# Statistics of the feed-forward's first two chunks of x, at other places in VectorE's order

## The edit

The statistics of the feed-forward's first chunk of x (four tiles) stood in one block ahead of pass 60. Now one tile's `bn_stats` stands ahead of each of the passes 57, 58, 59 and 60, and the moments of the four ahead of pass 61. The statistics and moments of the second chunk, which stood between the low parts of weight groups 1 and 2, now stand behind the low part of group 8, the last of down's weights. No instruction's shape changes and none is added or left out but for repeated waits.

```diff
             for m_ in range(MACROS - 1):
-                if m_ == MACROS - 4:
+                if MACROS - 3 - TB <= m_ < MACROS - 3:
                     dve.wait_ge(x1_done, 2 * FCHUNK // CHUNK)
-                    first_statistics(0)
+                    ffn_tile_statistics(nc.vector, lambda tile: ffn_tiles(x_res, 0, tile), ffn, "x", m_ - (MACROS - 3 - TB),
+                                        ffn["x_chain"])
+                if m_ == MACROS - 3:
+                    ffn_moments(nc.vector, ffn, "x", range(TB), ffn["x_chain"], 0, ffn["x_var_done"], EPS)
                 macro(m_)
...
             weight_lo(0, 1)
-            first_statistics(1)
             y_statistics(CHUNKS - 2)
             weight_lo(2, 3)
...
             weight_lo(8)
+            first_statistics(1)
             output_lo(MACROS - 1)
```

## What the kernel has to compute

```python
# x: (2, 2048, 256) float32; 16 heads of 64; band |i - j| <= 64; scores outside the band are 0
def _layernorm(x, axis=-1, eps=1e-05):
    m = jnp.mean(x, axis=axis, keepdims=True)
    v = jnp.var(x, axis=axis, keepdims=True)
    return (x - m) / jnp.sqrt(v + eps)

def attn(x):
    Q, K, V = heads(x @ Wq + bq), heads(x @ Wk + bk), heads(x @ Wv + bv)
    scores = jnp.einsum('bhid,bhjd->bhij', Q, K)
    p = jax.nn.softmax(jnp.where(band, scores, 0.0), axis=-1)
    return merge(p @ V) @ Wo + bo

def ffn(x):                       # integer weights times 1/127; hidden 768
    h = jax.nn.silu(x @ wg.T) * (x @ wu.T)
    return h @ wd.T

x = x + _layernorm(attn(_layernorm(x)))
x = x + _layernorm(ffn(_layernorm(x)))
```

## Baseline

| what | before |
| --- | --- |
| time, median of 3 runs | 957.69 us (957.66 to 957.74) |
| profiled execution: its own time | 961.05 us |
| profiled execution: span | 959.3 us |
| TensorE matmul busy | 923.4 us (96%) |
| VectorE busy | 765.4 us (80%) |
| ScalarE busy | 586.1 us (61%) |
| GpSimd busy | 411.0 us (43%) |
| granted TensorE clock, mean | 0.994 |

### One profiled run, no edit

One profiled execution on the slowest core, in us unless ns is written; L12 is line 12 of the kernel. 1 busy time (PEld: TensorE's weight loads), 2 busy tenths in 40 slices (PEclk: granted clock), 3 DMA queues, 4 the chain that ended last, 5 costly groups with the idle time before them and its releaser, 6 DMA issues. The chain is left out here.

```text
span 959.3 us, 23220 instructions
## 1 busy us (share of the span) xinstructions
PE 923.4 (96%) x8023; PEld 808.9 (84%) x8023; DVE 765.4 (80%) x2873; ACT 586.1 (61%) x1836; POOL 411.0 (43%) x782
## 2 busy tenths in 40 slices
PE   4899999999999999999999999999999998999997
PEld 3478898989898989898888989898988886888896
DVE  4856878787878787878879787878787887888876
ACT  3246667675756666757676666666675776544543
POOL 3513444443535354444353534444444444335433
PEclk9999999999999999999999999999999999999999
DMA  9100000000000000000000000000000030000101
GB/s 324 47 1 4 5 1 2 1 2 2 2 1 2 2 2 1 2 2 2 2 2 1 1 2 2 2 2 2 2 2 1 2 100 1 23 24 30 38 23 45
DMA packets 12812, 17.02 MB, mean 18 GB/s; under 512 B 588, under 2 KB 11493, under 8 KB 12696
## 3 DMA queue, kind: packets, MB, share of 16 engines
q1 hardware_dynamic: 11992, 13.35, 4.1%
q10 hardware_dynamic: 704, 2.17, 0.6%
HBM read 11.22 MB, written 4.19 MB: 16 GB/s over the span
## 5 line engine op out<-in xcount | busy, mean ns | idle before, releaser
L1339 POOL TENSOR_SCALAR s<-s,neg_em,inv 128x256 f32<-128x256 f32 x512 | 277.9, 556 | 0.1
L926 ACT ACTIVATE s<-s,neg_m 128x256 f32<-128x256 f32 x512 | 254.4, 501 | 0.0
L1121 DVE CUSTOM_DVE_ANT_0 s<-ps_st,masks 128x256 f32<-128x256 f32 x512 | 186.2, 420 | 0.6 <-issue 0.6
L1336 POOL TENSOR_TENSOR r<-em,inv 128x12 f32<-128x12 f32 x128 | 27.1, 212 | 355.9 <-DVE inv L1153 355.9
L663 PE MATMUL ps_st<-ident,s 128*128 128x128 f32 x1024 | 134.8, 275 | 3.9 <-DVE m L1121 2.6
L924 ACT ACTIVATE em<-neg_m 128x4 f32<-128x4 f32 x128 | 26.6, 208 | 175.6 <-DVE neg_m L1126 175.6
L699 PE MATMUL ps_row<-pt,v 128*64 128x128 f32 (+1 forms) x1536 | 125.3, 312 | 0.7 <-DVE ot_lo L1139 0.7
L663 PEld LDWEIGHTS ps_st<-ident,s 128*128 128x128 f32 x1024 | 113.0, 141 | 14.0 <-issue 7.7
L1133 DVE COPY pt<-ps_st 128x512 f32<-128x512 f32 x128 | 87.5, 684 | 36.8 <-PE ps_st L663 34.9
L699 PEld LDWEIGHTS ps_row<-pt,v 128*64 128x64 f32 x1536 | 91.5, 137 | 27.7 <-issue 1.0
L926 ACT ACTIVATION_READ_ACCUMULATOR s<-s,neg_m 128x1 f32 x512 | 98.5, 192 | 0.0
(11 more groups left out here) (258 smaller groups left out, 2364.2 us busy)
## 6 DMA issues: line engine op xcount, KB each, us to landing
x_res<-in_x SPq DMA_DIRECT2D x8, 512.0 KB, 10.3
out<-f_y SPq DMA_DIRECT2D x14, 256.0 KB, 2.1
raw_k<-in_wk ACTq DMA_DIRECT2D x1, 1024.0 KB, 9.0
raw_v<-in_wv SPq DMA_DIRECT2D x1, 1024.0 KB, 10.3
raw_q<-in_wq ACTq DMA_DIRECT2D x1, 1024.0 KB, 11.9
raw_o<-in_wo SPq DMA_DIRECT2D x1, 1024.0 KB, 10.4
f_int_gate<-in_w_gate SPq DMA_DIRECT2D x1, 768.0 KB, 4.6
f_int_up<-in_w_up SPq DMA_DIRECT2D x1, 768.0 KB, 7.8
```

The lines of the kernel that those rows point to most:

```text
L926: last = nc.scalar.activation(s[:, slot, u, :], s[:, slot, u, :], ACT.Exp, bias=neg_m[:, slot, u:u + 1], accum_out=total[:, slot, u:u + 1])
L1121: nc.vector.tensor_tensor_reduce(out=s[:, slot, u, :], in0=ps_st[k % 2][h][:, tile * WIN:(tile + 1) * WIN], in1=masks[:, at:at + WIN], sca ...
L1339: last = nc.gpsimd.tensor_scalar(s[:, slot, u, :], s[:, slot, u, :], neg_em[:, slot, u:u + 1], inv[:, slot, u:u + 1], ALU.add, ALU.mult)
```

## Timing with the edit

The kernel needs nearly the same time, 0.27% less.

| what | before | after |
| --- | --- | --- |
| time, median of 21 runs each | 958.59 us | 955.85 us |
| ratio, 95% interval | | 0.9973 (0.9965 to 0.9981) |
| profiled execution, span | 959.3 us | 953.6 us |

The ratio is 2.6 us of 958.6 (1.8 to 3.4). The two spans differ by 5.7 us, and that is not the change: TensorE comes to pass 57, ahead of which no instruction is changed, 3.51 us earlier in the trace after. The next two fences show, of before and then of after, the timeline of one matmul of the start-up, where 1.53 us of it already stand in the wait.

The account below looks back on a forecast made before the run. The prediction took TensorE to bound the kernel, so that only its idle stretches can give time back. From 957.7 us it took 1.4 behind the last pass and 0.3 around pass 60, rounded to 955.9 us, range 955.1 to 957.0.

Parts of the forecast that it names:

- the term of 1.4 us: Behind the last pass: moving the second chunk's statistics and moments away saves 1.4 us of TensorE's 1.71 us of waits.
- Pass 60 and its neighbours: Passes 57 to 61: up to 0.66 us back in 60, 0.2 paid in 57 and 58 each; net about 0.3.
- The new place: Ahead of the last output's low part: VectorE's idle 2.72 us has room for the 2.0 us put there.
- The other side: Passes 57 to 62 pay every delay in full (1.6 us), another wait takes the gain: near 959.7 us; slower 0.05.

## Looking back

### Why the prediction was right, and where its sum was off

The forecast was 955.9 us and 955.85 us was measured. The absolute figure flatters the steps: the kernel before took 957.69 us in the runs that the forecast started from and 958.59 us in the runs beside the changed kernel, so the gain forecast was 1.8 us against 2.6 measured (1.8 to 3.4). By its chances the forecast held a change within 0.2% to be likelier (0.53) than a larger gain (0.42); the gain measured is 0.27%.

**The main cause.** The second chunk's statistics and moments, 2.0 us of VectorE, held up two chains behind the last attention pass, and the change frees both. (The forecast had them right ahead of the low part for which TensorE waits; the attention output's own statistics stand between the two, and they are where the second chain begins.) With that move alone the kernel took 956.01 us, a ratio of 0.9977, and the stretch from the first weight transposes to the feed-forward's first matmul went from 21.68 to 19.74 us. One chain runs through VectorE's low part of a weight group to TensorE's next weight transposes, which waited 1.23 us. The other runs through the attention output's own statistics to GpSimd's power and, because GpSimd works in order, to its scaling of the last two pairs of heads, for which TensorE waited 0.48 us. With only the second chain made early, by putting the chunk's statistics behind the attention output's, the stretch got 0.49 us shorter. With the low part made early and GpSimd's power left at about its old time the first wait went and 1.82 us of waits for GpSimd replaced it: no gain at all (a ratio of 1.0013, 1.0000 to 1.0027). So the low part's wait of 1.23 us could be cashed only because GpSimd's power came 2.0 us earlier too.

**The step that was mis-sized.** The forecast counted 1.4 us for this stretch, because it held that the output projection behind the weight transposes needs the output part just being split, so that it could start only some 0.9 us earlier. It does not: the trace after has that projection's first matmul at 790.70, while the low part it was said to need runs from 790.59 to 791.28. The program shows the same: the second group of the last output projection waits for the output of pass 61, and the part being split there is that of pass 62. In the trace before, that low part ran from 795.43 to 796.11 and the projection began at 796.04: close together, which looked like a dependency, though the projection began 0.07 us too early for one. Counted from the first weight transposes, the projection now begins at 6.34 us (790.70 less 784.36) instead of 7.75 (796.04 less 788.29), 1.41 us earlier and not 0.9. With TensorE's wait for GpSimd gone as well, the term of 1.4 us measured 1.90 in the traces.

**Pass 60 and its neighbours.** Forecast: 0.66 us back in pass 60, 0.2 us paid in each of passes 57 and 58, the moments in pass 61 mostly hidden, net 0.3. With this part alone the trace from pass 57 to the weight transposes is 0.49 us shorter, and in the whole change 0.42; the kernel with this part alone took a ratio of 0.9994 (0.9985 to 1.0003), by which a gain of this size cannot be told from none. The size held in the traces, the shares did not quite: pass 57's wait of 0.20 us was made up within the pass, most of pass 58's 0.40 us stayed, and pass 61's 0.79 us came back in full. The last was hidden by another cause than the forecast's, which was that VectorE would arrive earlier. Measured against TensorE it came later: at pass 61's first masks VectorE led the trace before by 3.03 us (750.23 less 747.20), where TensorE led by 3.83 (749.89 less 746.06). What hid the moments, as far as the two traces show, is GpSimd's residual add: in either kernel VectorE's second masks of that pass start only as it ends (752.92 against 752.97 before, 748.98 against 749.03 after), and the moments fit into the time that was lost there.

**The new place.** That VectorE's idle 2.72 us ahead of the last output's low part would hold the 2.0 us put there was right: 0.72 us of idle time are left there.

**The other side.** The way to a slower kernel was that delays are handed on from pass to pass and each is paid in full. Its two numbers do not fit: 1.6 us on top of 957.7 is 959.3, and the 959.7 it names takes 2.0 us, four statistics of 0.35 and the moments' 0.6. It was given 0.05, and it does not show: TensorE's lead over the trace before is 3.93 us just ahead of pass 62, against 3.51 just ahead of pass 57.

### What to carry to other kernels

Work in an engine's list delays everything behind it in that list, so count every chain that passes the place, and move it only where all of them have room: freeing the chain with the longer wait brought nothing here while the other stayed late. Take the dependency of the next step from the program's waits, not from two times that coincide in a trace. And compare two traces from a common mark behind the start: here the starts alone differed by 3.5 us, more than the change.

### What the runs showed of the hardware

VectorE's negation of 128x4 maxima, 0.17 us long in the median of its 128 executions, took 1.27 us in pass 61 of the kernel before: it was recorded from 751.72 to 752.99 while GpSimd's residual add ran from 751.70 to 752.97. After the change, where the negation began later, it took 0.37 us and ended with the same add, at 749.06 against 749.03. In pass 57 it is the same: it ended at 706.63 against 706.61 for the add before, and at 703.15 against 703.12 after. So a delay on VectorE ahead of an instruction that is held up in this way can cost nothing: TensorE's lead over the trace before fell from 3.89 to 3.04 us with the moments ahead of pass 61's masks, and was back at 3.93 at the end of that pass.

This is how the Trainium skill, page "SBUF — State Buffer", section "Who interferes with whom", describes the port pair that VectorE and GpSimd share: whichever engine has it keeps it for the whole instruction and the other waits, and `tensor_scalar` in its two-port forms is among those that need it. The four pairs of end times agree with that rule. No run here took the add away to test it, and none shows which form the negation ran in.
